# Phase A of a four-phase vision-tower kernel: order of the score matmuls, place of the attention sums, and the division of gate and up into 128 + 64 features

**Trace summary.** The page is one execution under the profiler, slowest core; times in us unless marked ns, Lnnn a source line. Parts: engine busy times, 40 slices in busy tenths (PEclk is TensorE's granted clock), DMA queues, the critical chain, the costliest instruction groups (busy, mean ns, idle before and its releaser), DMA issues. The chain is left out here.

```text
span 3624.7 us, 84806 instructions
## 1 busy us (share of the span) xinstructions
PE 3095.3 (85%) x28268; PEld 2601.4 (72%) x28268; DVE 2563.1 (71%) x7157; ACT 1337.0 (37%) x3352; POOL 1537.9 (42%) x3695
## 2 busy tenths in 40 slices
PE   4999999999999999994899999799999999924444
PEld 3788888888888788874566666589999999813333
DVE  4778777887777766664777777666666666566666
ACT  1343344433434334440222222234444334335554
POOL 3555555555555555550555555411111111123333
PEclk9999999999999999997999999999999999956667
DMA  3111111111111111101011111111111111122221
GB/s 84 39 35 35 37 40 40 35 34 37 40 40 33 37 37 40 40 12 26 27 33 30 33 30 33 39 36 36 36 36 37 36 37 36 30 83 68 68 68 57
DMA packets 252925, 146.05 MB, mean 40 GB/s; under 512 B 140740, under 2 KB 241732, under 8 KB 252772
## 3 DMA queue, kind: packets, MB, share of 16 engines
q1 hardware_dynamic: 252868, 145.34, 15.3%
HBM read 100.16 MB, written 38.67 MB: 38 GB/s over the span
## 5 line engine op out<-in xcount | busy, mean ns | idle before, releaser
L479 PE MATMUL bank<-a_xf_t,a_w_gu 96*128 96x256 f32 x1568 | 378.8, 385 | 7.1 <-ACT a_xf_t L762 0.7
L479 PEld LDWEIGHTS bank<-a_xf_t,a_w_gu 96*128 96x128 f32 x1568 | 284.6, 191 | 51.2 <-DVE a_gated L957 18.5
L1776 POOL TENSOR_TENSOR c_r<-c_mv,c_eps 128x1 f32<-128x1 f32 x98 | 18.5, 189 | 657.7 <-DVE c_mv L1799 657.7
L1280 PE MATMUL bank<-b_w,b_y_t 96*128 96x384 f32 x784 | 287.8, 489 | 1.7 <-ACT b_y_t L1340 1.7
L1321 ACT ACTIVATE b_gelu<-b_z 128x384 f32<-128x384 f32 x196 | 102.4, 523 | 448.6 <-DVE b_z L1447 448.6
L533 PE MATMUL bank<-a_w_tok,a_pixels 128*128 128x192 f32 x1176 | 206.0, 333 | 35.1 <-DVE keep L943 33.9
L1995 PE MATMUL bank<-d_ident,d_xq 112*96 112x112 bf16 x224 | 27.4, 304 | 238.1 <-DVE d_xq L2125 238.1
L533 PEld LDWEIGHTS bank<-a_w_tok,a_pixels 128*128 128x128 f32 x1176 | 194.8, 194 | 40.1 <-DVE keep L943 33.9
L1003 DVE TENSOR_TENSOR a_scores<-bank,a_mask 128x384 f32<-128x384 f32 x392 | 190.5, 547 | 41.9 <-PE bank L491 41.7
L1311 PE MATMUL bank<-b_w,b_g_t 128*128 128x192 f32 x1176 | 209.4, 328 | 0.7 <-ACT b_g_t L1332 0.7
L491 PEld LDWEIGHTS bank<-a_qk_t 16*128 16x128 f32 x2352 | 171.2, 187 | 44.4 <-DVE a_scores L1003 25.6
(11 more groups left out here) (316 smaller groups left out, 8717.0 us busy)
## 6 DMA issues: line engine op xcount, KB each, us to landing
residual<-a_h_new SPq DMA_DIRECT2D x49, 192.0 KB, 2.1
b_h_in<-residual SPq DMA_DIRECT2D x98, 96.0 KB, 1.9
residual<-b_h_new SPq DMA_DIRECT2D x98, 96.0 KB, 1.7
c_h_in<-residual SPq DMA_DIRECT2D x196, 48.0 KB, 2.1
c_h_res<-residual SPq DMA_DIRECT2D x196, 48.0 KB, 2.0
residual<-c_h_new SPq DMA_DIRECT2D x196, 48.0 KB, 1.9
d_h_in<-residual SPq DMA_DIRECT2D x28, 336.0 KB, 3.8
d_h_again<-residual SPq DMA_DIRECT2D x28, 336.0 KB, 3.6
```

The costliest lines, as they stand in the source:

```text
L479: last = pe.matmul(gu_p[j % 2][:, part * N2:(part + 1) * N2], w_gu[:, k, part, j * 128:(j + 1) * 128], xf_t[:, k, :], start=(k == 0), stop ...
L1280: last = pe.matmul(up_p[half], y_t[:, p, k, :], w1[:, k, half * HALF:(half + 1) * HALF], start=(k == 0), stop=(k == KT - 1))
```

**Timings so far.**

| what | value |
|---|---|
| time, median of 3 runs | 3629.0 us (3627.82 to 3629.06) |
| the profiled execution | 3626.49 us, its span 3624.7 us |
| TensorE, VectorE, ScalarE, GpSimd busy over the span | 85%, 71%, 37%, 42% |
| 100 to 400 us (phase A): PE, VectorE, ScalarE, GpSimd busy of 300 us | 289.64, 237.08, 118.84, 167.65 us; granted clock 0.98 |
| 1300 to 1500 us (phase A): the same, of 200 us | 193.66, 137.20, 80.62, 111.94 us; granted clock 0.99 |
| two copies into `xf` (L746, one step) | 0.80 us on ScalarE |
| transposes of the normalised attention (L473, one step) | 0.64 us on TensorE |
| tanh of one block (L672) | 0.38 us on ScalarE |
| `gated_ffn` of one block (L954, L957) | 0.41 + 0.42 us on VectorE |

**Computes.**

```python
h = tok(x)                                   # (64*196, 768) @ (768, 192) + b
x = layernorm(h)
# linear attention over each image, 12 heads of 16
latent = silu(rmsnorm(x, ln_w) @ w_comp)     # 192 -> 128
q, k, v = split(latent @ w_qkv)
q_f, k_f = elu(rope(rmsnorm(q))) + 1, elu(rope(rmsnorm(k))) + 1
out = causal_sum(q_f, k_f, v * gate) / causal_sum(q_f, k_f)
x = x + rmsnorm(out, memn_w) @ w_proj * silu(latent @ w_outgate)
# feed-forward: gate and up contract the 192 features
xn = rmsnorm(x, ffn_ln_w)
x = x + (silu(xn @ w1) * (xn @ w2)) @ w3     # 192 -> 512 -> 192
h = h + x
```

**Modification.** Four things are done in phase A. The score matmuls of a chunk go round the four row groups (`j` inside, `g` outside), and so the four score banks are finished together. The state matmuls stand ahead of the scores of the second chunk, the attention sums of the first chunk stand ahead of the second projection, and the two sum banks are exchanged. Gate and up contract 128 rows, and then 64: two blocks are made as a pair, and the 64-row matmuls of the two lie in the upper and lower half of the rows, for which `xf` holds features 128 to 191 twice, by two more copies on ScalarE. The second gated block (`gated_ffn(.., 1)`) stands ahead of the normalisation of the attention on VectorE, and the second pair of gate and up waits for both blocks of the first.

```diff
         gated = sb("gated", [128, GJ, N2])
@@ -322,8 +323,9 @@
         sum_p = bank[0][:, 2 * D:2 * D + 2]
         lat_p = bank[1][:LAT, 0:N2]
         kv_p = bank[1][:, 0:C * HG * 4 * (DH + 1)].rearrange("p (c g x) -> p c g x", c=C, g=HG)
-        sums_p = [bank[1][:, 0:HG * FC], bank[0][:, 0:HG * FC]]
+        sums_p = [bank[0][:, 0:HG * FC], bank[1][:, 0:HG * FC]]
         xt_p = bank[1][:KP, 0:KT * N2].rearrange("p (k n) -> p k n", k=KT)
+        xft_p = bank[1][:, 0:2 * N2].rearrange("p (k n) -> p k n", k=2)
         qkr_p, vg_p = [bank[2], bank[4]], [bank[3], bank[5]]
         qt_p, kt_p = [bank[2], bank[4]], [bank[3], bank[5]]
...
@@ -405,10 +407,14 @@
         loads = [
             (ident[:], t["ident"]), (w_tok[:], t["w_tok"]), (b_tok[:], t["tok_b"].partition_broadcast(FC)),
             (w_comp[:], t["w_comp"]), (w_lat[:], t["w_lat"]), (w_proj[:], t["w_proj"]),
-            (w_gu[:], t["w_gu"]), (w_down[:], t["w_down"]),
+            (w_gu[0:KP, 0], t["w_gu"][:, 0]), (w_gu[KP:128, 0], t["w_gu"][0:128 - KP, 1]),
...
@@ -473,24 +479,35 @@
                         last = pe.transpose(to[:, k, c * FC:(c + 1) * FC], of[:, c, k * KP:(k + 1) * KP], ident[:])
                 return last
 
-            def gate_up(n, j):
+            def gate_up_wide(pair):
+
+                for j in (2 * pair, 2 * pair + 1):
+                    for part in range(2):
+                        pe.matmul(gu_p[j % 2][:, part * N2:(part + 1) * N2], w_gu[:, 0, part, j * 128:(j + 1) * 128],
+                                  xf_t[:, 0, :], start=(part == 0), stop=False, skip_group_check=True)
+
+            def gate_up_rest(pair):
+
                 for part in range(2):
-                    for k in range(KT):
+                    for i, j in enumerate((2 * pair, 2 * pair + 1)):
+                        r = slice(64 * i, 64 * i + 64)
                         last = pe.matmul(gu_p[j % 2][:, part * N2:(part + 1) * N2],
-                                         w_gu[:, k, part, j * 128:(j + 1) * 128], xf_t[:, k, :],
-                                         start=(k == 0), stop=(k == KT - 1))
-                last.then_inc(gu_done, 1)
+                                         w_gu[r, 1, part, j * 128:(j + 1) * 128], xf_t[r, 1, :],
+                                         start=False, stop=True, skip_group_check=True)
+                        if part == 1:
+                            last.then_inc(gu_done, 1)
 
             def all_scores(n, p, c):
 
-                for j in range(4):
-                    if c:
-                        pe.wait_ge(st_masked, (n - 1) * 8 + j + 1)
-                    for g in range(HG):
+                for g in range(HG):
+                    for j in range(4):
+                        if c and g == 0:
+                            pe.wait_ge(st_masked, (n - 1) * 8 + j + 1)
                         r = slice(32 * j, 32 * j + DH)
                         last = pe.matmul(bank[4 + j][:, g * FC:(g + 1) * FC],
                                          qk_t[r, p, c, 1, g, :], qk_t[r, p, c, 0, g, :], start=True, stop=True)
-                    last.then_inc(st_done, 1)
+                        if g == HG - 1:
+                            last.then_inc(st_done, 1)
 
             def project(c):
 
@@ -549,7 +566,6 @@
                     pe.wait_ge(lat_ready, s1[0])
                     project(0)
                 if s2:
-                    all_scores(*s2, 1)
 
                     n, p = s2
                     pe.wait_ge(vf_ready, n)
@@ -560,47 +576,42 @@
                                              v_f[:, p, c, 4 * g:4 * g + 4, 0:DH + 1],
                                              start=True, stop=True)
                     last.then_inc(kv_done, 1)
+                    all_scores(n, p, 1)
+
+                    reuse(pe, state_ready, n, 1)
+                    if s0:
+                        pe.wait_ge(h_ready, s0[0])
+                    attend(n, p, 0)
                 if s1:
                     if s2:
                         pe.wait_ge(st_masked, (s2[0] - 1) * 8 + 6)
                     project(1)
-                if s2:
-
-                    n, p = s2
-                    pe.wait_ge(kv_masked, n)
-                    reuse(pe, state_ready, n, 1)
-                    attend(n, p, 0)
                 if s3:
                     n, p = s3
                     reuse(pe, hn_ready, n, 1)
                     if s2:
                         pe.wait_ge(st_masked, s2[0] * 8)
-                    gate_up(n, 0)
+                    gate_up_wide(0)
+                    gate_up_rest(0)
                 if s2:
 
                     n, p = s2
                     pe.wait_ge(st_masked, n * 8)
+                    pe.wait_ge(kv_masked, n)
                     pe.wait_ge(state_ready, n)
-                    if s0:
-                        pe.wait_ge(h_ready, s0[0])
                     attend(n, p, 1)
-                if s3:
-                    gate_up(s3[0], 1)
-                if s2:
-                    by_token(s2[0], 0)
-                    by_token(s2[0], 1).then_inc(pv_done, 1)
+                    by_token(n, 0)
+                    by_token(n, 1).then_inc(pv_done, 1)
                 if s3:
                     n, p = s3
-                    pe.wait_ge(gated_ready, (n - 1) * GJ + 1)
-                    gate_up(n, 2)
+                    pe.wait_ge(gated_ready, (n - 1) * GJ + 2)
+                    gate_up_wide(1)
                 if s2:
                     n, p = s2
                     pe.wait_ge(o_ready, n)
                     transpose4(xt_p, o).then_inc(ot_done, 1)
                 if s3:
-                    n, p = s3
-                    pe.wait_ge(gated_ready, (n - 1) * GJ + 2)
-                    gate_up(n, 3)
+                    gate_up_rest(1)
                 if s2:
                     n, p = s2
...
                     pe.wait_ge(xf_ready, n)
                     if s0:
                         pe.wait_ge(xt_copied, s0[0])
-                    transpose4(xt_p, xf).then_inc(xft_done, 1)
+                    for c in range(C):
+                        pe.transpose(xft_p[:, 0, c * FC:(c + 1) * FC], xf[:, c, 0:128], ident[:])
+                        last = pe.transpose(xft_p[:, 1, c * FC:(c + 1) * FC],
+                                            xf[:, c, 128:256], ident[:])
+                    last.then_inc(xft_done, 1)
 
...
@@ -691,14 +706,15 @@
                                              ACT.Tanh, scale=0.5)
                         nc.scalar.copy(v_raw[:, c].rearrange("p h e -> p (h e)"), vg_p[c][:, 0:D])\
                             .then_inc(act_read, 1)
-                if s2:
+                        if s2 and c == 0:
+                            copy_sums(s2[0], 0)
+                if s2 and not s1:
                     copy_sums(s2[0], 0)
                 if s3:
                     tanh_up(s3[0], 0)
+                    tanh_up(s3[0], 1)
                 if s2:
                     copy_sums(s2[0], 1)
-                if s3:
-                    tanh_up(s3[0], 1)
                 if s2:
                     n, p = s2
...
@@ -743,7 +759,8 @@
                     n, p = s2
                     act.wait_ge(xr_ready, n)
                     for c in range(C):
-                        last = nc.scalar.activation(xf[:, c, :], x1[:, c, :], ACT.Copy, scale=x_r[:, c:c + 1])
+                        nc.scalar.activation(xf[:, c, 0:D], x1[:, c, :], ACT.Copy, scale=x_r[:, c:c + 1])
+                        last = nc.scalar.activation(xf[:, c, D:256], x1[:, c, 128:D], ACT.Copy, scale=x_r[:, c:c + 1])
                     last.then_inc(xf_ready, 1)
...
@@ -1069,6 +1086,8 @@
                             last = tt(qs[:, :, :, a:a + 8], qn[:, :, :, b:b + 8],
                                       sin.unsqueeze(2).broadcast_to([FC, 2, H, 8]), ALU.mult)
                         last.then_inc(qks_ready, 1)
+                if s3:
+                    gated_ffn(s3[0], 1)
                 if s2:
 
                     n, p = s2
@@ -1083,8 +1102,6 @@
                         last = tt(o[:, c].rearrange("p (h e) -> p h e", e=DH), sums[c][:, :, 0:DH],
                                   den[:, 1, of[c]].unsqueeze(2).broadcast_to([FC, H, DH]), ALU.mult)
                     last.then_inc(o_ready, 1)
-                if s3:
-                    gated_ffn(s3[0], 1)
```

More of the change, by code:

```diff
@@ L235, in phase_a @@
         w_proj = sb("w_proj", [KP, KT, D])
-        w_gu = sb("w_gu", [KP, KT, 2, GH])
+        w_gu = sb("w_gu", [128, 2, 2, GH])
         w_down = sb("w_down", [128, GJ, D])
-        col = sb("col", [KP, 3, KT])
+        col = sb("col", [KP, 2, KT])
+        col_gu = sb("col_gu", [128, 2])
         rope_cs = sb("rope_cs", [CH, C, 2, DH])
@@ L304, in phase_a @@
         x_r = sb("x_r", [FC, C])
-        xf = sb("xf", [FC, C, D])
-        xf_t = sb("xf_t", [KP, KT, N2])
+        xf = sb("xf", [FC, C, 256])
+        xf_t = sb("xf_t", [128, 2, N2])
         up_tanh = sb("up_tanh", [128, GJ, N2])
@@ L407, in phase_a @@
```

(12 more changed lines are left out.)

**Outcome.** Slower: a run takes 5.7% more time than it did.

The changed kernel takes 3836.8 us (median of 4 runs, 3831.75 to 3837.32), against 3628.4 us before in the same comparison: a ratio of 1.0573, with a 95% interval of 1.0554 to 1.0591. It is slower by 208 us; the forecast was 3744 us.

A forecast was written before the change was run, and what follows sets the result against it. The prediction took TensorE and, as second bound, VectorE's ordered list to bound phase A. A longer chain, copies and score banks summed to 2.6 us a step, say 2.4, about 115 us over 48 steps: 3744 us, range 3625 to 3800.

The forecast's parts named there:

- TensorE's savings: Phase A on TensorE: scores give back up to 2.1 us, gate and up about 1.7, in all 3.8 us a step.
- the order adds about 2 us: From the end of VectorE's sine part to the gated attention: 7.35 us instead of 5.4, so 2 us more a step.
- The sum: Chain from sine part to gated attention: gated blocks, second pair's matmuls, transposes, tanh and features, together 7.35 us.
- the sum said 115: Whole loss in phase A: 2.6 us a step, say 2.4 after shifts, about 115 us over 48 full steps.
- the narrow matmuls: Second pair's narrow gate and up matmuls on TensorE, after the transposes: put at 0.9 us in the chain.
- the two copies into `xf`: Extra copies into a tile TensorE already waits for: about 0.5 us more a step.
- the second pair's own matmuls, behind the wait: TensorE, after the first gated block: wide matmuls 1.9 us, transposes 0.6, narrow matmuls 0.9.
- scores which finish together: Phase A's score banks, finished together after the change: a cost of 0.1 us a step.
- The other side: VectorE's list closes up, TensorE stays the bound and keeps 3.8 us over 48 steps: 3447 us; chance of faster 0.21.

**Why the prediction was right in its direction and short in its size.**

The changed kernel is 208 us slower than before, 3836.8 against 3628.4 us, because TensorE stands idle for 4.4 us in each step, waiting for two gated blocks, and is then given half its clock. About half of the loss is the longer chain of the step, and half is the clock. The forecast had the first and not the second: 3744 us, and 3800 at most.

1. **That TensorE's savings would turn into waiting: right.** The savings are there. Twelve scores that alternate between the four row groups take 0.95 us, 1.92 before, and eight 64-row records that alternate between two halves take 1.14 us, where all in the upper half they took 1.99. The Trainium skill says in "TensorE: Matmul & The Clock Gate", part 3 on packing small matmuls, that matmuls in different row groups run at the same time; the traces agree, with these numbers. But with the second pair taken apart again and the features held once, the kernel took 3633.8 us, 0.17% over the time before. That run kept the rounds of the scores, which save 1.9 us a step, the early sums and the 128 + 64 division, and it ran at full clock. From 1300 to 1500 us TensorE was busy for 186.69 us in it, and for 193.66 before, and the time did not fall. So TensorE's work does not set the step; by the traces the chain does that runs from `h` along VectorE's list to the gated attention and over `xf` to the next `h`.

2. **That the order adds about 2 us between the sine part on VectorE and the gated attention: right.** The sum was 7.35 us in place of 5.4. With TensorE's wait filled by matmuls that nobody needs, and so at full clock, that stretch was 1370.41 to 1377.70, 7.29 us, and the kernel took 3732.0 us, 103 us over the time before, where the sum said 115. (One term was too small even so: the narrow matmuls took 1.14 us and not 0.9; most others a little less than put.) With the pair taken apart and its remaining wait filled too, the kernel took 3653.2 us, so 79 of the 103 us are the joined pair and its order. What is left, 24 us, is about the price of the two copies into `xf`: 0.48 us a step in the stretch from the gated attention to the next `h`, where the forecast had 0.5.

3. **The term that was mis-sized: the second pair's own matmuls, behind the wait.** The sum put the four wide matmuls at 1.9 us, as they were before. They took 3.78, the transposes behind them 1.06 and not 0.60, the narrow ones 1.57 and not 1.14; from the sine part to the gated attention it was 1415.87 to 1425.81, 9.94 us. (Over fifteen steps that stretch took 8.7 to 10.1 us, 9.6 on average, against 7.3 in each step with the wait filled.) The granted clock was 1.00 before the wait, 0.50 and then 0.62 in the next two stretches of matmuls, and 1.00 again in the third. The forecast had the wait in kind, but put its price for what runs behind it at nothing, without a reason. Filling it gave back 105 us (3836.8 to 3732.0), while it added 4.2 us of work to each step. The Trainium skill describes this in "TensorE: Matmul & The Clock Gate" under "HAM oscillation — how this bites in real kernels": a wait (there for a DMA) in each turn of a loop lets the clock fall to half, and each turn then starts slow. The trace agrees: 0.50 behind the wait of 4.45 us.

4. **That scores which finish together would cost 0.1 us: no.** VectorE waits 1.23 us for the second chunk's scores where it waited 0.80, but the state sums are ready when it comes to them. From `h` to the end of the sine part it is 17.77 us after and 17.98 before.

5. **The other side**, TensorE as the bound with 3.8 us a step kept, did not come near: with the joined pair undone nothing was gained even at full clock (3633.8 us without the copies, 3653.2 with them and the wait filled). In those two runs the second pair's 64-row matmuls lay one after the other, so the whole saving together with the old chain was not measured.

The clock also explains two surprises among the runs. With the pair taken apart and VectorE's old order back, the copies kept, the kernel took 3753.4 us: a wait of 1.80 us was left, and two of three steps shown ran at 0.82 to 0.86 of the clock. With that wait filled it took 3653.2 us. Without the copies, and with the 64-row matmuls one after the other and so slower, the wait was 0.95 us, the clock stayed at 1.00, and the time was 3633.8 us. That the slower matmuls kept the clock, by shortening the wait, fits this, but was not tried apart from the copies. Open is why a slow step was less slow with the pair taken apart but VectorE's new order kept (3717.3 us).

**What to carry to other kernels.**

When a change makes the busiest engine faster, find first the engine that releases it, and sum the new chain; here the sum said 115 us of loss, and 103 were measured at full clock. Then look at each new wait of TensorE and price what runs behind it at half clock as well: the wait of 4.4 us cost 105 us in 49 steps beyond its own length. A joined pair of blocks that needs two buffers free at once waits for the later one, and what was interleaved before should stay so unless something else fills the gap.

**What the runs showed of the hardware that was not expected.**

The clock fell behind a shorter wait than was expected. With the second pair taken apart a wait of 1.80 us was left in each step, and the granted clock over the step was 0.82 and 0.86 in two steps and 1.00 in the next, with the same wait. With the features also held once, two waits of 0.95 and 0.8 us stood in a step, and the clock stayed at 1.00. Eighteen unneeded matmuls a step, 4.18 us by the trace, made a kernel 105 us faster.
